# Routed feed-forward of one block: words of block numbers instead of tables of them, fixed places for results, pads and paired weights on SyncE

### Which function is being tuned?

```python
x = x + tanh(g_xattn[0]) * xattn(layernorm(x), ctx, ctx)        # x [32, 128, 128]
h = layernorm(x)
weights = softmax(h @ gW + gb)                                   # 15 experts
topv, topi = top_k(weights, 3)
gated = (one_hot(topi, 15) * topv[..., None]).sum(-2)
routed = einsum('ebtd,bte->btd', stack(h, rW1, rb1, rW2, rb2), gated)   # gelu between, 256 wide
x = x + tanh(g_ffn[0]) * (stack(h, sW1, sb1, sW2, sb2).sum(0) + routed + h)   # shared, 512 wide
```

### Which lines change?

The 10 row and place numbers and 5 expert numbers of four units become three words: TensorE's small matmuls add up the numbers, each times its power of two, and every engine takes its field out of a word in a register with a division and a remainder. ScalarE, TensorE and VectorE now read one word for four units instead of five, SyncE three instead of ten. Results go to places fixed at compile time, a paired unit's in one store; where a token's result lies is found by VectorE in 14 steps for each half instead of 8. The loads of `pair_w1` and ScalarE's five pad stores of the second half move to SyncE; ScalarE's read of the next word moves from the end of the fourth unit to that of the second. Two clearing stores go.

```diff
@@ SyncE
-                    _, codes[u // NX] = nc.values_load_multi_w_load_instructions(block_table[0:1, u // NX, 0:2, :], engines=[mybir.EngineType.SP],
+                    _, (words[u // NX], pairs, experts[u // NX]) = nc.values_load_multi_w_load_instructions(
+                        block_words[0:1, u // NX, :], engines=[mybir.EngineType.SP], min_val=0, max_val=(1 << 24) - 1, skip_runtime_bounds_check_because=WORD_BOUND)
...
+            def load_pair_w1(q):
+                if q >= 1:
+                    sp.wait_ge(l1_done, q * NX * CR)
                 for i in range(2):
+                    e = nc.s_assert_within(experts[q] // (1 << 4 * (PAIRED + i)) % 16, 0, E - 1, skip_runtime_bounds_check_because=EXPERT_BOUND)
+                    sp.dma_start(pair_w1[:, i], w1_chunks[:, bass.ds(e * CR + CS, CR), :]).then_inc(pair_w1_in, 16)
...
             def store_rows(u):
-                half = u // NB
+                half, v = divmod(u, NB)
                 sp.wait_ge(y_ready, u + 1)
-                if not paired(u):
-                    sp.dma_start(yd[half][bass.ds(out_at(u), BLK), :].rearrange("(p c) d -> p c d", c=BC), y_rows[u % NY]).then_inc(rows_out[u % NY], 16)
-                    return
-                for i in range(2):
-                    sp.dma_start(yd[half][bass.ds(out_at(u, i), P), :], y_rows[PAIRED][:, i, :]).then_inc(rows_out[PAIRED], 16)
+                at = (NF + v // NX if paired(u) else v - v // NX) * BLK
+                dst = yd[half][at:at + BLK, :].rearrange("(c p) d -> p c d" if paired(u) else "(p c) d -> p c d", c=BC)
+                sp.dma_start(dst, y_rows[u % NY]).then_inc(rows_out[u % NY], 16)
...
+                if u % NX == 2:
+                    load_pair_w1(u // NX)
                 store_rows(u - NY)
-                if 20 <= u < 30:
+                if 18 <= u < 30:
                     sp.wait_ge(pads_ready, 2)
-                    pad_rows(1, u - 20)
+                    for e in range((u - 18) * E // 12, (u - 17) * E // 12):
+                        pad_rows(1, e)
@@ ScalarE
-            def load_pair_w1(q):
-                for i in range(2):
-                    act.dma_start(pair_w1[:, i], w1_chunks[:, bass.ds(experts_of[q][PAIRED + i] * CR + CS, CR), :]).then_inc(pair_w1_in, 16)
...
+            def expert(u, i=0):
+                return nc.s_assert_within(experts_of[u // NX] // (1 << 4 * (u % NX + i)) % 16, 0, E - 1, skip_runtime_bounds_check_because=EXPERT_BOUND)
...
-                if u == 18:
-                    act.wait_ge(pads_ready, 2)
-                if u in (18, 20, 22, 24, 26):
-                    pad_rows(1, 10 + (u - 18) // 2)
                 if u + 2 < NU and not paired(u + 2):
                     lead_rows(u + 2)
-                if paired(u) and u + 1 < NU:
+                if u % NX == 1 and u + NX < NU:
                     read_experts(u // NX + 1)
-                    load_pair_w1(u // NX + 1)
@@ VectorE, back_rows
                 if part == 0:
-                    ins = nc.vector.tensor_tensor(where[:], expert_iota.unsqueeze(1).unsqueeze(1).broadcast_to(shape),
+                    ins = nc.vector.tensor_tensor(past, row.unsqueeze(3).broadcast_to(shape), first_past, ALU.is_ge)
+                elif part == 1:
+                    ins = nc.vector.tensor_tensor(past, past, past_whole, ALU.mult)
+                elif part == 2:
+                    ins = nc.vector.tensor_tensor(past, past, to_whole, ALU.add)
...
-                if 21 <= u < 29:
-                    back_rows(u - 21)
+                if 17 <= u < 17 + BACK:
+                    back_rows(u - 17)
...
-                if NB + 10 <= u < NB + 18:
-                    back_rows(u - NB - 2)
+                if NB + 10 <= u < NB + 10 + BACK:
+                    back_rows(u - NB - 10 + BACK)
```

More of the change, by code:

```diff
@@ L54, in flamingo_kernel @@
     SPARE = (E - 1) * AREA + BT + 2 * BLK
-    LEAST = BT * K // P
-    UNITS = LEAST + NT
     HALF_ROWS = (E + 1) * AREA
-    OUT_CODES = 128
-    UNIT_CODES = HALF_ROWS // P
     EXPERT_BOUND = "a slot holds one of the experts"
[L61 to L64, removed]
+    WORD_BOUND = "codes are at most 8 bits each, three to a word"
+    PAIR_BOUND = "codes of units are at most 9 bits each, two to a word"
     VP = 64
     ROUTE = 8
-    TABLE = 7
+    BACK = 14
+    TABLE = 6
     PIECES = -(-NCH // 4)
@@ L73, in flamingo_kernel @@
     kd = nc.dram_tensor("k_split", [2, P, 2, GK], F32)
-    yd = [nc.dram_tensor(f"outs_by_unit{h}", [(OUT_CODES + 1) * P, D], F32) for h in range(2)]
+    yd = [nc.dram_tensor(f"outs_by_block{h}", [NB * BLK, D], F32) for h in range(2)]
     def paired(u):
@@ L113, in flamingo_kernel @@
         expert_base = con[:, at + E:at + 2 * E]
-        before = con[:, at + 2 * E:at + 3 * E]
-        at += 3 * E
+        at += 2 * E
+        before_rows, through_rows, own_rows, before_units = (con[:, at + i * E:at + (i + 1) * E] for i in range(4))
+        at += 4 * E
         floors = con[:, at:at + 2]
-        pair_vals, unit_vals, expert_vals, one_col = (con[:, at + 2 + i:at + 3 + i] for i in range(4))
-        at += 6
+        pair_vals, unit_vals, expert_vals, odd_unit = ([con[:, at + 2 + i:at + 3 + i] for i in n] for n in (range(3), range(3, 5), range(5, 10), range(10, 11)))
+        at += 13
         slot_iota = con[:, at:at + SLOTS]
         unit_iota = con[:, at + SLOTS:at + SLOTS + NT]
-        spare_outs = con[0:1, at + SLOTS + NT:at + 2 * SLOTS + NT]
+        spare_words = con[0:1, at + SLOTS + NT:at + SLOTS + NT + 3]
         after_r = sb("after_r", [P, P], F32R)
@@ L165, in flamingo_kernel @@
         counts = sb("counts", [EP, 2])
[L166 to L170, removed]
+        filled = sb("filled", [P, 3])
+        slot_of = sb("slot_of", [P, 3])
+        block_at = sb("block_at", [P, SLOTS])
+        unit_at = sb("unit_at", [P, NT])
+        block_words = sb("block_words", [1, 2 * NW, 3], I32)
         pad_count = sb("pad_count", [1, EP])
         pad_pair = sb("pad_pair", [1, EP], I32)
-        moved = sb("moved", [P, 2, E])
-        where = x2T[:, 0:GB * HALF // 2 * K * E].rearrange("p (t k e) -> p t k e", k=K, e=E)
+        moved = sb("moved", [P, 2, 3, E])
+        where, past = (m.rearrange("p (t k e) -> p t k e", k=K, e=E) for m in (x2T[:, 0:GB * HALF // 2 * K * E],
+                                                                              oT[:].rearrange("p u t -> p (u t)")[:, 0:GB * HALF // 2 * K * E]))
         move = placed[:].rearrange("p b k e -> p (b k e)")[:, 0:GB * HALF // 2 * K].rearrange("p (t k) -> p t k", k=K)
@@ L661, in gather @@
                 if n % (HALF * GB * K) == 0:
-                    pool.wait_ge(back_step, half * 8 + 8)
+                    pool.wait_ge(back_step, (half + 1) * BACK)
                     for q in range(NY):
-                        pool.wait_ge(rows_out[q], rounds(q, NW * (half + 1)))
+                        pool.wait_ge(rows_out[q], 16 * NW * (half + 1))
                 if j < NG - 1:
@@ L668, in gather @@
                     b, k = divmod(m, K)
-                nc.gpsimd.indirect_dma_start(back[j][:, k * GB + b, :], None, yd[half][0:UNITS * P, :],
+                nc.gpsimd.indirect_dma_start(back[j][:, k * GB + b, :], None, yd[half][:, :],
                                              bass.IndirectOffsetOnAxis(ap=back_row[:, j, b * K + k:b * K + k + 1], axis=0)).then_inc(back_in[j] if j < NG - 1 else last_in[b], 16)
@@ L1092, in table @@
-                    nc.vector.tensor_copy(slot_of[:], ps[:, 4:8]).then_inc(slot_out, 1)
+                    nc.vector.tensor_copy(slot_of[:], ps[:, 4:7]).then_inc(slot_out, 1)
+                    to_whole, past_whole, first_past = (moved[:, h, i, :] for i in range(3))
+                    nc.vector.tensor_tensor(to_whole, ps[:, 64:64 + E], expert_base, ALU.subtract).then_inc(table_ready, 1)
+                    nc.vector.tensor_scalar(past_whole, ps[:, 80:80 + E], float(NF * BLK + (NT - 1) * P), None, ALU.add).then_inc(table_ready, 1)
@@ L1096, in table @@
+                    nc.vector.tensor_scalar(block_at[:], slot_iota, slot_of[:, 0:1], filled[:, 0:1], ALU.is_equal, ALU.mult).then_inc(unit_found, 1)
+                    dve.wait_ge(unit_found, 2 * h + 2)
+                    nc.vector.tensor_tensor(unit_at[:], unit_at[:], block_at[:, NF:SLOTS], ALU.add).then_inc(at_ready, 1)
                 else:
                     dve.wait_ge(table_done, h + 1)
-                    code, expert, unit = (ps[0:1, i * SLOTS:(i + 1) * SLOTS] for i in range(3))
@@ L1100, in of_wholes @@
[L1100 to L1107, removed]
@@ L1112, in table @@
-                    dve.wait_ge(code_step, h + 1)
-                    nc.vector.tensor_tensor(outs_at[:, :, 0:PAIRED], of_wholes(unit), of_wholes(block_free[:]), ALU.add).then_inc(table_ready, 1)
-                    nc.vector.tensor_tensor(outs_at[:, :, PAIRED:NX + 1], of_units(unit), of_units(block_free[:]), ALU.add).then_inc(table_ready, 1)
+                    for i in range(3):
```

(53 more changed lines are left out.)

95 lines of the change are left out of this document (39 added, 56 removed).

### What did one profiled run look like?

How to read it: one execution, slowest core, us unless ns; L and a number is a source line. 1 busy time by engine, 2 the same in 40 slices (tenths; PEclk the granted TensorE clock), 3 DMA queues, 4 the chain that set the end, 5 groups by cost and what they waited for, 6 DMA issues and landing times.

```text
span 418.2 us, 11621 instructions
## 1 busy us (share of the span) xinstructions
PE 362.1 (87%) x3716; PEld 316.4 (76%) x3716; DVE 277.6 (66%) x955; ACT 259.2 (62%) x592; POOL 227.1 (54%) x245
## 2 busy tenths in 40 slices
PE   3479999999999999997998988698898889999930
PEld 1258878777878788876998888688788887999930
DVE  6266877888889889785556566447755442687872
ACT  4338889988989896867564445354555556474400
POOL 6850110176767666573376543007777664777771
PEclk9999999999999999999999999999999999999995
DMA  4659583949573639535366566456766652233232
GB/s 145 151 162 243 180 215 106 269 127 269 187 206 114 196 120 265 179 96 177 101 198 204 173 183 187 140 162 196 212 201 207 194 143 61 77 84 100 77 84 61
DMA packets 67043, 67.45 MB, mean 161 GB/s; under 512 B 9764, under 2 KB 57636, under 8 KB 66984
## 3 DMA queue, kind: packets, MB, share of 16 engines
q1 hardware_dynamic: 54936, 48.83, 39.6%
q0 software_dynamic: 6352, 13.02, 10.8%
q10 hardware_dynamic: 5696, 4.87, 4.3%
HBM read 38.47 MB, written 27.85 MB: 159 GB/s over the span
## 4 chain that ended last, share of the span: by engine, by line
PE 50%; POOL 11%; issue 8%; DVE 8%; ACT 6%; ACTq 5%; SPq 5%; DMA 5%; POOLq 0%; DVEq 0%
PE psum L1612 8%; PE psum L1449 8%; POOL k_heads L669 8%; PE psum L1466 6%; PE psum L1429 3%; ACTq L843 3%; PE psum L1587 3%; DVE max_cols L970 3%; POOL q_stack L669 2%; PE psum L1396 2%; PE psum L1590 2%; PE psum L1439 2%; PE psum L1572 2%; ACTq L838 2%; PE psum L1486 2%
## 5 line engine op out<-in xcount | busy, mean ns | idle before, releaser
L607 POOL DMA_INDIRECT rows_by_expert<-xn_all,row_of x96 | 94.8, 988 | 56.8 <-ACT probs L750 24.3
L854 ACT ACTIVATE probs<-psum,b1c 128x256 f32<-128x256 f32 (+1 forms) x160 | 58.7, 430 | 53.8 <-PE psum L1612 22.6
L750 ACT ACTIVATE probs<-psum 77x512 f32<-77x512 f32 x128 | 68.9, 590 | 3.5 <-PE psum L1449 1.3
L669 POOL DMA_INDIRECT k_heads<-outs_by_unit,back_row x60 | 57.4, 956 | 24.8 <-issue 15.2
L1612 PE MATMUL psum<-w_all,probs 128*128 x512 | 67.5, 275 | 0.1
L1612 PEld LDWEIGHTS psum<-w_all,probs 128*128 128x128 f32 x512 | 62.5, 192 | 0.3 <-issue 0.3
L970 DVE TENSOR_REDUCE max_cols<-psum 128x4 fp32r<-128x312 f32 x128 | 55.2, 473 | 7.2 <-PE psum L1429 6.7
L1449 PE MATMUL psum<-q_stack,k_heads 128*77 128x128 f32 x512 | 54.2, 243 | 0.7 <-ACT q_stack L742 0.4
L1449 PEld LDWEIGHTS psum<-q_stack,k_heads 128*77 128x77 f32 x512 | 43.7, 151 | 12.9 <-issue 5.6
L1150 DVE TENSOR_TENSOR probs<-psum,probs 128x256 f32<-128x256 f32 (+1 forms) x80 | 28.2, 368 | 29.7 <-PE psum L1612 28.5
L1429 PE MATMUL psum<-k_heads,q_stack 128*128 128x312 f32 x128 | 38.9, 384 | 5.2 <-DMA q_stack<-q_split 4.7
(11 more groups left out here) (186 smaller groups left out, 761.2 us busy)
## 6 DMA issues: line engine op xcount, KB each, us to landing
w_raw<-rows_by_expert SPq DMA_DIRECT2D x48, 128.0 KB
outs_by_unit<-probs SPq DMA_DIRECT2D x48, 128.0 KB
q_stack<-q_split SPq DMA_DIRECT2D x21, 256.0 KB
pair_w<-in_w_chunks ACTq DMA_DIRECT2D x32, 128.0 KB
q_split<-q_parts SPq DMA_DIRECT2D x7, 512.0 KB, 5.1
k_heads<-k_split SPq DMA_DIRECT2D x90, 39.0 KB
k_split<-w_all SPq DMA_DIRECT2D x8, 312.0 KB, 2.5
x_all<-in_x SPq DMA_DIRECT2D x8, 256.0 KB, 5.1
```

Of the source, the lines that this page charges most:

```text
L607: nc.gpsimd.indirect_dma_start(xd[half][:, :], bass.IndirectOffsetOnAxis(ap=row_of[:, r, m:m + 1], axis=0), xn2_all[:, r * GB + m // K, :] ...
L669: nc.gpsimd.indirect_dma_start(back[j][:, k * GB + b, :], None, yd[half][0:UNITS * P, :], bass.IndirectOffsetOnAxis(ap=back_row[:, j, b * ...
L750: nc.scalar.activation(probs[0:KV, n % 2, hg * 512:(hg + 1) * 512], st_ps[hg % 2][0:KV, :], ACT.Exp, scale=SCALE).then_inc(exp_done, 1)
L854: ins = nc.scalar.activation(hid[u % 2][:, c, i * size:(i + 1) * size], psum[:, 2 + c, i * size:(i + 1) * size], ACT.Gelu, bias=b1c[:, bas ...
```

### How fast was the old version?

| | |
|---|---|
| median of 3 runs | 422.87 us (420.69 to 428.82) |
| profiled execution: time / span | 420.04 us / 418.2 us |
| TensorE busy | 362.1 us, 87% |
| VectorE / ScalarE / GpSimd busy | 277.6 / 259.2 / 227.1 us |
| 225 to 345 us (most of the routed loop) | TensorE busy 103.61 of 120 us, clock 1.00 |
| 345 us to the end | GpSimd busy 46.81 of 73.2 us |

### Did it help?

Change in run time: -2.7%.

The changed kernel took 412.88 us (median of 4, 411.89 to 413.67) against 424.28 us (median of 4, 420.69 to 428.82): a ratio of 0.9733, 95% interval 0.9686 to 0.9781. Its profiled execution took 411.89 us, with a span of 410.1 us.

The account below looks back on a forecast made before the run. TensorE, fed late through ScalarE, was taken to bound twelve of 16 periods and SyncE the four around the pads; 13 us gained less 1 us for VectorE gave 12 us off 422.87, 411 us, range 404 to 418 us.

Parts of the forecast that it names:

- TensorE waits for ScalarE once in four units, and about 1.1 of 1.4 us come back.: Routed loop: ScalarE, between table read and next gelu, holds the chain; 1.1 of 1.4 us return per four units.
- The divisions and remainders: In the routed loop's registers: they take the rest of the 1.4 us per four units beyond the 1.1 us regained.
- The gain comes from taking both the read and the loads' issue off that place.: Between ScalarE's table read and next gelu, 2.27 us: loads' issue goes to SyncE, the one-word read behind the second unit.
- SyncE is the limit around the pads, and nothing is gained there.: Four of 16 periods, around second half's pads: SyncE sheds most reading, takes five pads and weights' loads; nothing gained.
- VectorE's passes cost 1 us.: In the loop: 12 more passes of about 0.52 us, six in units 42 to 55; 1 us taken off.
- The loop's gain moves the end by as much, if the gathers keep up.: Behind the loop GpSimd gathers without a break; the end moves equally if first half's gathers keep up with 7.8 us periods.
- The way to the other side, arithmetic ahead of every gelu and SyncE late with the weights,: Across 64 units: SyncE falls behind during pads, arithmetic precedes every gelu and layer 2; at 0.2 us each, 424 us.

Follow-up runs that it names:

- the version with the fastest loop: The changed kernel with seven of the second half's pad stores on ScalarE in units 18 to 24, eight on SyncE in units 18 to 25: 405.27 us.

### Why was the prediction right?

411 us was forecast for a kernel that took 412.88 us, 11.4 us less than before where 12 had been expected. The main cause of the gain is that the reads of numbers from the table into the engines' registers became short: one word where ScalarE, TensorE and VectorE had read five numbers, three where SyncE had read ten. With the words and the fixed places alone, and no pad, load or read moved, the kernel took 412.68 us; with the reads in that kernel made as long as before, 426.77 us. SyncE's read alone made as long gave 414.06 us, so some 12.7 of the 14.1 us go with the other three engines. A read cost 0.22 to 0.31 us for every number.

*TensorE waits for ScalarE once in four units, and about 1.1 of 1.4 us come back.* Right, and a little small. The period of four units went from 8.92 us to 7.48 us (from 279.37 to 286.85 us in the chain after), and to 7.64 us in the mean of the last seven; TensorE was busy for 30.00 of 30 us. The divisions and remainders, expected to eat 0.3 us of it, cost nothing that can be seen there. What the forecast left out is that TensorE stood for its own read too: in the last seven periods of the kernel before, 5.9 us for ScalarE's gelu and 1.7 us behind its own read of five numbers. No run separates the two.

*The gain comes from taking both the read and the loads' issue off that place.* Half right. In the periods where TensorE is the limit, the place of the loads counts: with the loads put back on ScalarE the last seven were 0.49 us longer each. The place of the read doesn't, once it is one word: put back behind the fourth unit alone it made them 0.05 us longer. And for the whole kernel the moves paid nothing, since SyncE, which took over pads and loads, is the limit elsewhere. Moved together on top of short reads they left the time where it was (412.88 against 412.68 us): 7.7 us won in eleven periods, 6.8 us lost around the pads. The move of the weights' loads and ScalarE's read on top of long reads made it 431.5 us. The forecast didn't separate the read's length from its place, and for the time of the kernel it was the length.

*SyncE is the limit around the pads, and nothing is gained there.* Right about the engine in the changed kernel, mis-sized: 5.8 us were lost over four periods (39.62 to 45.46 us). With five pads back on ScalarE these periods took 39.00 us and the kernel 408.4 us; with seven pads there, and all pads earlier, 405.3 us.

*VectorE's passes cost 1 us.* Not settled: with six of the 14 steps of each half left out it took 411.4 us, and the runs overlap.

*The loop's gain moves the end by as much, if the gathers keep up.* The condition was the right one to name, and it is just met. The loop ended 9.7 us earlier and the kernel 8.1 us earlier, since GpSimd now gathers without a break from 279.73 us to the end: 96 gathers at 1.25 us. By this trace a faster second half of the loop alone would bring next to nothing; an earlier end of the first half would, or fewer gathers. The version with seven pads on ScalarE shows the latter: without twelve of its gathers, 15 us of GpSimd's time, it took 400.6 us instead of 405.3.

Term by term in the traces: 8.8 us were won in the last seven periods, where the forecast's rate of 1.1 us gives 7.7; 4.0 us in the first four, where it gives 4.4; and 5.8 us were lost around the pads, where zero stood. That is 7.0 us for the loop where the forecast's terms come to 12. The two profiled executions are 8.1 us apart, with 2.7 us of that there before the loop's first mark, and the medians are 11.4 us apart, since the profiled one of before was among its fastest (420.04 us against a median of 424.28). So that 411 us came so close to the median is in part luck: the time around the pads was mis-sized by 5.8 us.

*The way to the other side, arithmetic ahead of every gelu and SyncE late with the weights,* didn't come to pass as a whole, though SyncE did fall behind around the pads. And something of the kind is in the rest of the change: words, fixed places and 14 steps with the reads kept long come to 1.0066 of the kernel before (1.0025 to 1.0108), some 3 us more. Which of them costs it was not tried.

### What carries over to other kernels?

Reading numbers into an engine's registers costs by the count, so pack what several steps need into one word and take it apart in registers; look for it on the engine that stands between two others' work, and on the busiest engine itself, whose own read here left it idle for 0.2 to 0.6 us in nine of fifteen periods of the kernel before. Before moving an issue from a waiting engine to another, look at the other's fullest stretch and not at its mean: SyncE waited 20 us for results over the loop and was still the limit for 25 us around the pads. And when a stretch is made faster, ask which engine now runs without a break: here it is GpSimd, whose start is set by the first half's last store.

### What did the runs show of the hardware?

A read into registers took 0.29 to 0.31 us for one number, 0.86 for three, 1.13 to 1.24 for five and 2.24 for ten: nearly in proportion, with one number read on ScalarE, VectorE and TensorE, five on the same three, and three and ten on SyncE.

TensorE stood still twice, for 2.80 and 1.49 us, between 264.2 and 268.9 us in the changed kernel, and behind it eight matmuls that take 0.89 us elsewhere took 2.05 and 1.71 us. The granted clock fell behind that pause, from 1.00 to 0.50, which is 1.2 of 2.4 GHz:

```profile
264.20:267.00 2.80, 0.02 (x1) 0.02 (x1) 0.86 (x2) 0.00 (x0) 0.00 (x0) 1.00 0.22 67
269.00:271.00 2.00, 2.00 (x10) 2.00 (x11) 0.00 (x0) 0.61 (x2) 0.00 (x0) 0.50 0.81 232
```

So this stall at the change of halves cost more than its own length. The kernel before stood there too, but for 1.76 us at most (up to 270.97 us), and its clock stayed at 1.00 from 264 to 276 us. The Trainium skill ("TensorE: Matmul & The Clock Gate", "What's actually happening") says that the clock is at the lower level when the engine is idle or cold; the rows of the changed kernel agree, those of the kernel before show that a shorter pause need not bring it down.

In the version with the fastest loop, TensorE was busy for 50.00 of 50 us with DMAs at 222 GB/s beside it. A row load in the changed kernel once took 4.67 us to land (at 314.77 us) where one at 265.05 us took 1.88 us. TensorE stood 0.7 us for row loads in its last seven periods.
